# Attention denominators: pair sums gathered by accumulating transfers and counted twice a chunk

### Which function is being tuned?

```python
q = (x @ Wq + bq).reshape(n, H, C)           # n = 4096, H = 4, C = 32
k = (x @ Wk + bk).reshape(n, H, C)
v = (x @ Wv + bv).reshape(n, H, C)
attn = jnp.einsum('nhc,mhc->hnm', q, k) / np.float32(np.sqrt(C))
neg = jnp.where((adj == 0.0)[None], -jnp.inf, attn)
m = jnp.max(neg, axis=-1, keepdims=True)
e = jnp.where(mask[None], 0.0, jnp.exp(neg - m))
denom = jnp.sum(e, axis=-1, keepdims=True)
alpha = e / jnp.where(denom == 0.0, 1.0, denom)
out = jnp.einsum('hnm,mhc->hnc', alpha, v)
...
return beta * x_r + (1.0 - beta) * out       # then a residual and a norm
```

### What does the change do?

- A buffer `E_sum` (4 heads x 512 columns) is added.
- POOL's sum of a pair goes to `E_sum` for pair 0 of a chunk and into the odd tile's slot for the others. The add of pairs 1 to 15 now waits until TensorE has read both tiles (`summed` of the odd tile).
- For pairs 1 to 14 POOL then issues one accumulating transfer for each half, which adds the half's 128x1024 f32 (512 KB) to `E_sum`. Each waits for its own add and for the transfer before it on that half.
- ScalarE may write an odd slot again only when the transfer of the pair two before has landed.
- TensorE counts twice a chunk: once `E_sum`, at tile 1 of the next chunk, and once pair 15, at tile 2. The steps that finish a chunk (copy of the denominators, division, gate, mix, turn, norm, store) move two to four tiles later.

```diff
@@ -665,6 +665,7 @@
 
 
         E = sb("E", [P, 4, HEADS * CHUNK])
+        E_sum = sb("E_sum", [P, HEADS * CHUNK])
         K = sb("K", [P, HEADS, N], F32R)
         QA = sb("QA", [P, HEADS, CHUNK], F32R)
         QB = sb("QB", [P, HEADS, CHUNK], F32R)
@@ -709,6 +710,7 @@
         exp_done = sem("exp_done")
         summed = sem("summed")
         pair_added = sem("pair_added")
+        sum_in = [sem(f"sum_in{s}") for s in range(2)]
         counted = sem("counted")
         sums_read = sem("sums_read")
         denoms_read = sem("denoms_read")
@@ -722,11 +724,12 @@
         y_out = sem("y_out")
 
         PAIRS = NT // 2
+        MOVED = PAIRS - 2
         PREP = HEADS + QT * (HEADS * KC + 1) + 2
         FINISH = 2
 
 
-        DIVIDE_AT, LOGIT_AT, GATE_AT, MIX_AT, XR_AT, TURN_AT, NORM_AT = (4, 5, 6, 8), 9, 10, 12, 13, 14, 16
+        DIVIDE_AT, LOGIT_AT, GATE_AT, MIX_AT, XR_AT, TURN_AT, NORM_AT = (6, 7, 8, 10), 11, 12, 14, 15, 16, 18
 
         def bank(b):
             return psum[:, b * BANK:(b + 1) * BANK]
@@ -819,7 +822,7 @@
                             load_t(c + 1, 0)
                         if t % 2 == 0 and with_prep and quarter_of(c, t // 2):
                             load_q(*quarter_of(c, t // 2))
-                        if with_finish and t == 16:
+                        if with_finish and t == 20:
                             store(c - 1)
 
                 def store(c):
@@ -875,12 +878,23 @@
                             part_ = slice(2 * hp * CHUNK, 2 * (hp + 1) * CHUNK)
 
                             pool.wait_ge(exp_done, HEADS * (NT * c + 2 * q + 1) + 2 * hp + 2)
-                            pool.wait_ge(summed, NT * c + 2 * q + 1)
+                            if q > 0:
+                                pool.wait_ge(summed, NT * c + 2 * q + 2)
+                            elif c > 0:
+                                pool.wait_ge(counted, 2 * (c - 1) + 1)
 
                             pool.wait_ge(mask_t_ready, min(PAIRS * c + q + 3, PAIRS * NC))
                             pool.wait_ge(mask_q_ready, min(4 * (QT * (c + 1) + 1) + q + 2, 4 * NT))
-                            pool.tensor_tensor(E[:, q % 2, part_], E[:, q % 2, part_], E[:, 2 + q % 2, part_], ALU.add)\
+                            dst = E_sum[:, part_] if q == 0 else E[:, 2 + q % 2, part_]
+                            pool.tensor_tensor(dst, E[:, q % 2, part_], E[:, 2 + q % 2, part_], ALU.add)\
                                 .then_inc(pair_added, 1)
+                            if 1 <= q <= MOVED:
+
+                                pool.wait_ge(pair_added, 2 * (PAIRS * c + q) + hp + 1)
+                                if c > 0 or q > 1:
+                                    pool.wait_ge(sum_in[hp], 16 * (MOVED * c + q - 1))
+                                pool.dma_start(E_sum[:, part_], E[:, 2 + q % 2, part_], accum_op=ALU.add)\
+                                    .then_inc(sum_in[hp], 16)
                 rsqrt(pool, LAST_NORMS + 2 + NC - 1, QT)
 
             @block.scalar
@@ -912,7 +926,7 @@
                     act.activation(att[:, :], bank(OUT_BANK), ACT.Copy).then_inc(sums_read, 1)
 
                 def copy_denominators(c):
-                    act.wait_ge(counted, PAIRS * (c + 1))
+                    act.wait_ge(counted, 2 * (c + 1))
                     act.activation(denom[:, :], bank(DEN_BANK), ACT.Copy).then_inc(denoms_read, 1)
 
                 def gate(c, base):
@@ -934,18 +948,23 @@
                             query(c + 1, side_base(c) + 1, 0)
                         if t == 0 and with_finish:
                             copy_sums(c - 1)
-                        if t == 2 and with_finish:
+                        if t == 4 and with_finish:
                             copy_denominators(c - 1)
                         for h in range(HEADS):
                             act.wait_ge(scores_done, HEADS * (NT * c + t) + h + 1)
 
                             q = t // 2
-                            if t % 2 == 0 and h == 0:
-                                at_least(act, counted, PAIRS * c + q - 1)
-                            if t % 2 == 1 and h == 0:
-                                at_least(act, summed, NT * c + t - 3)
-                            if t % 2 == 1 and h % 2 == 0:
+                            if h % 2 == 0 and (t % 2 == 0 or q == 2):
                                 at_least(act, pair_added, 2 * (PAIRS * c + q - 2) + h // 2 + 1)
+                            if t % 2 == 1 and h % 2 == 0 and q != 1:
+
+                                at_least(act, sum_in[h // 2], 16 * (MOVED * c + max(q - 2, 0)))
+                            if t % 2 == 1 and h == 0 and q == 1:
+                                at_least(act, counted, 2 * c)
+                            if t == 1 and h == 0:
+                                at_least(act, summed, NT * c - 2)
+                            if t == 5 and h == 0:
+                                act.wait_ge(summed, NT * c + 2)
                             act.activation(E[:, exp_slot(t), h * CHUNK:(h + 1) * CHUNK], bank(h % 2), ACT.Exp)\
                                 .then_inc(exp_done, 1)
                             if t == 0 and with_prep and h > 0:
@@ -1056,15 +1075,19 @@
                                               start=(t == 0), stop=(t == NT - 1))
                     mm.then_inc(summed, 1)
 
-                def count_pair(c, q):
-
-                    pe.wait_ge(pair_added, 2 * (PAIRS * c + q + 1))
-                    if q == 0:
+                def count(c, part):
+
+                    if part == 0:
+                        for hp in range(2):
+                            pe.wait_ge(sum_in[hp], 16 * MOVED * (c + 1))
                         at_least(pe, denoms_read, c)
+                    else:
+                        pe.wait_ge(pair_added, 2 * PAIRS * (c + 1))
                     for h in range(HEADS):
-                        mm = nc.tensor.matmul(bank(DEN_BANK)[h * C:(h + 1) * C, :], ones[:, :],
-                                              E[:, q % 2, h * CHUNK:(h + 1) * CHUNK],
-                                              start=(q == 0), stop=(q == PAIRS - 1))
+                        src = E_sum[:, h * CHUNK:(h + 1) * CHUNK] if part == 0 else \
+                            E[:, 2 + (PAIRS - 1) % 2, h * CHUNK:(h + 1) * CHUNK]
+                        mm = nc.tensor.matmul(bank(DEN_BANK)[h * C:(h + 1) * C, :], ones[:, :], src,
+                                              start=(part == 0), stop=(part == 1))
                     mm.then_inc(counted, 1)
 
                 def body(c, with_prep, with_finish):
@@ -1090,10 +1113,8 @@
                         sum_values(c, t - 1)
                         j = sides(items[3:5], c, base, j)
 
-                        if t % 2 == 1 and t > 1:
-                            count_pair(c, (t - 3) // 2)
-                        elif t == 1 and with_finish:
-                            count_pair(c - 1, PAIRS - 1)
+                        if t in (1, 2) and with_finish:
+                            count(c - 1, t - 1)
                         j = sides(items[5:], c, base, j)
 
                 pe.wait_ge(keys_split, HEADS * NC)
@@ -1106,7 +1127,8 @@
                     body(c, True, True)
                 body(NC - 1, False, True)
                 sum_values(NC - 1, NT - 1)
-                count_pair(NC - 1, PAIRS - 1)
+                for part_ in range(2):
+                    count(NC - 1, part_)
                 base = side_base(NC - 1) + FINISH
                 finish = [item for items in side_order(False, True) for item in items]
                 sides(finish, NC, base, 0)
```

### What does the profiler show before the change?

How to read it: one execution, slowest core, us unless ns; L and a number is a source line. 1 busy time by engine, 2 the same in 40 slices (tenths; PEclk the granted TensorE clock), 3 DMA queues, 4 the chain that set the end, 5 groups by cost and what they waited for, 6 DMA issues and landing times. The chain is left out here.

```text
span 3126.0 us, 41892 instructions
## 1 busy us (share of the span) xinstructions
PE 2957.2 (95%) x13414; PEld 1823.8 (58%) x13536; DVE 2453.2 (78%) x3700; ACT 1738.5 (56%) x1877; POOL 1450.8 (46%) x823
## 2 busy tenths in 40 slices
PE   7999999999999998989988889999999999999997
PEld 6788777787787776668876434333433333333432
DVE  6888887888888977788888987786868687777821
ACT  5676666666665665657654214544444444544464
POOL 4445544555564434345544105444444445454564
PEclk9999999999999999999999769999999999999998
DMA  9999999999988786779984233233323324232220
GB/s 358 354 348 342 335 342 326 342 341 339 346 331 308 282 302 243 253 276 359 355 293 170 74 109 120 99 109 108 112 96 105 115 82 139 82 126 94 80 76 24
DMA packets 134505, 679.72 MB, mean 217 GB/s; under 512 B 13088, under 2 KB 18592, under 8 KB 68768
## 3 DMA queue, kind: packets, MB, share of 16 engines
q1 hardware_dynamic: 132640, 675.33, 60.1%
q10 hardware_dynamic: 1664, 1.72, 0.2%
HBM read 674.90 MB, written 2.10 MB: 217 GB/s over the span
## 5 line engine op out<-in xcount | busy, mean ns | idle before, releaser
L550 DVE TENSOR_TENSOR adj_lo<-raw,adj_hi 128x2048 fp32r<-128x2048 f32 x512 | 1201.2, 2367 | 237.6 <-ACT adj_hi L370 233.4
L370 ACT ACTIVATE adj_hi<-raw 128x2048 fp32r<-128x2048 f32 x512 | 978.3, 1916 | 479.7 <-DMA raw<-adj_t_dram 307.3
L882 POOL TENSOR_TENSOR E<-E 128x1024 f32<-128x1024 f32 x256 | 603.5, 2377 | 743.0 <-DVE mask_q L1148 628.3
L949 ACT ACTIVATE E<-psum 128x512 f32<-128x512 f32 x1024 | 577.1, 596 | 579.5 <-PE psum L1045 520.3
L1170 DVE CUSTOM_DVE_ANT_0 masked<-psum,mask_q 128x512 bf16<-128x512 f32 x1024 | 658.2, 687 | 158.0 <-PE psum L1010 157.3
L450 PE MATMUL psum<-adj_hi,x_hi 128*128 128x512 f32 x2048 | 587.5, 409 | 37.3 <-POOL x_lo L333 20.6
L457 PE MATMUL psum<-adj_lo,x_hi 128*128 128x512 f32 x2048 | 557.5, 394 | 16.3 <-DVE adj_lo L550 16.0
L1045 PE MATMUL psum<-QB,K 98*128 98x512 f32 x1024 | 561.8, 584 | 2.1 <-ACT E L949 2.1
L453 PE MATMUL psum<-adj_hi,x_lo 128*128 128x512 f32 x2048 | 557.4, 395 | 2.6 <-issue 2.6
L450 PEld LDWEIGHTS psum<-adj_hi,x_hi 128*128 128x128 f32 x2048 | 387.8, 192 | 146.4 <-issue 38.0
L457 PEld LDWEIGHTS psum<-adj_lo,x_hi 128*128 128x128 f32 x2048 | 387.0, 190 | 107.1 <-DVE adj_lo L550 25.9
(11 more groups left out here) (139 smaller groups left out, 1818.7 us busy)
## 6 DMA issues: line engine op xcount, KB each, us to landing
raw<-adj_t_dram SPq DMA_DIRECT2D x448, 1024.0 KB, 7.0
raw<-adj_dram SPq DMA_DIRECT2D x64, 1024.0 KB, 6.9
raw_q<-adj_dram SPq DMA_DIRECT2D x128, 512.0 KB, 4.7
raw_t<-adj_t_dram SPq DMA_DIRECT2D x128, 512.0 KB, 3.7
out_dram<-y SPq DMA_DIRECT2D x8, 256.0 KB, 2.5
w_sb<-weights_dram ACTq DMA_DIRECT2D x1, 960.0 KB, 9.1
X<-x_dram SPq DMA_DIRECT2D x1, 256.0 KB, 3.0
rows<-bias_rows_dram ACTq DMA_DIRECT2D x3, 64.0 KB, 11.2
```

The lines of the kernel that those rows point to most:

```text
L370: act.activation(adj_hi[:, slot, :], raw[:, slot, :], ACT.Copy, **sums)\
L550: nc.vector.tensor_tensor(adj_lo[:, slot, :], raw[:, slot, :], adj_hi[:, slot, :].bitcast(F32), ALU.subtract)\
L882: pool.tensor_tensor(E[:, q % 2, part_], E[:, q % 2, part_], E[:, 2 + q % 2, part_], ALU.add)\
L949: act.activation(E[:, exp_slot(t), h * CHUNK:(h + 1) * CHUNK], bank(h % 2), ACT.Exp)\
```

### How long did it take before?

| what | value |
|---|---|
| time, median of 3 runs | 3127.83 us (3127.15 to 3133.25) |
| the profiled execution: time, span | 3127.81 us, 3126.0 us |
| busy over the span: PE, DVE, ACT, POOL | 2957.2, 2453.2, 1738.5, 1450.8 us |
| mean busy share of the DMA engines, attention stage | 0.28 to 0.34 in most windows of 100 us, 0.17 in the last chunk |

### Faster or slower?

The kernel now needs 1.9% more time.

| kernel | median us | ratio to before, 95% interval |
|---|---|---|
| before | 3128.5 (4 runs) | 1 |
| changed | 3189.6 (3185.9 to 3195.8, 4 runs) | 1.0194 (1.0172 to 1.0217) |

The change costs 61 us; the two executions that were profiled are 58 us apart. From the page of the changed kernel: engine totals, the slices of clock and DMA share, the head of the chain that ended last, and two DMA lines (KB each, us to landing).

What follows compares the result with a forecast made beforehand. The prediction took TensorE's fixed order of work to bound the attention stage. From 3127.8 us it took 73 for removed counts, added 10 for the last chunk and 8 for first-count stalls: 3073 us, range 3020 to 3190.

Steps and rivals of the forecast that it cites:

- the counts bound the stage, and that taking them out pays: Attention stage: TensorE's order sets the time; removing 98 counts (104 us) in the first seven chunks returns 73 us.
- the wait for the transfers is nearly hidden in the first seven chunks: ScalarE's odd slots: some 11 us available, 4.7 for adds, about 6 left for issue and landing, taken as 6 to 7.
- The last chunk and the first counts: Last chunk: its counts' 15 us lost to waiting, some 10 us more; each chunk's first count stalls 1 us, adding 8.
- The other side that I named: Odd-slot wait: accumulating halves taking 12 us or more set a pair at about 12 us, giving 3280 us; slower 0.27.

### Why was the prediction wrong?

I forecast 3073 us, faster; the kernel took 3189.6 us. **The main cause: ScalarE may write an odd slot of exponentials only after an accumulating transfer that reads it has landed, and that landing comes too late. It waits 208.6 us for it, TensorE waits behind ScalarE, and this costs about 86 us: with the same 224 transfers taken from a buffer that nobody writes, so that ScalarE need not wait, the kernel took 3103.7 instead of 3189.6 us.**

The whole account, each step between two measured kernels (a difference is good to some 8 us):

| step | kernel | us |
|---|---|---|
| before | 16 counts a chunk | 3130.2 |
| 14 of 16 counts gone, adds in the old place | no transfers | 3033.5 (-97) |
| adds later, into the odd slot | no transfers | 3053.5 (+20) |
| transfers issued, 64 KB, ScalarE does not wait | transfers read V, which nobody writes | 3081.5 (+28) |
| their size 512 KB | transfers read V, as above | 3103.7 (+22) |
| ScalarE waits for the landing | the changed kernel | 3189.6 (+86) |

- **That the counts bound the stage, and that taking them out pays: right, and undersized.** The 112 counts of 1.06 us are 119 us. I gave 73 us in the first seven chunks and nothing in the last; without transfers 97 us came. VectorE, then busy 79 to 89 of 100 us, let them through.
- **That the wait for the transfers is nearly hidden in the first seven chunks: the step that failed.** I counted 11 us from a pair's first add to ScalarE's need of the odd slot, took off 4.7 us for the two adds, and had about 6 us left for issue and landing, which I put at 6 to 7. The landing was about that; the time left for it was not. I took the two adds as one piece, but POOL adds, issues, adds and issues. For the 104 pairs whose transfers an odd slot of the same chunk waits for, the second half's transfer is issued 6.4 us after the first add starts, and ScalarE is ready to write there after 10.6 us (medians of the changed kernel's trace). That leaves 4.2 us, and no accumulating transfer of 512 KB landed in less than 4.4. These second halves took 6.4 us in the median, and 50 of the 104 took 7 us or more; one issued at 2124.97 us took 7.9, beside the end of the first half, the first half of the next pair and two mask loads. So the wait is the rule and not a rare tail: ScalarE waited for 76 of these second halves, 188.0 us, and for only 9 first halves, 20.6 us. I put 10 us on it, all in the last chunk, where it was 35.3 us of waiting; the first seven chunks, where I put nothing, had 173.3 us. With half the bytes the second half was issued as late (6.4 us), landed in 4.0 us in the median, and ScalarE's wait fell to 109.8 us and the time to 3105.1 us. That is 84 us for half of the wait and half of the traffic, more than in proportion. The longest wait fell from 5.2 to 3.8 us.
- **A lower clock was in no term.** TensorE's mean granted clock from 1848 to 2960 us was 0.99 before and 0.95 after, and in the second window of 5 us from one 4.8 us wait of ScalarE on it was 0.56. With ScalarE's wait taken out it was 0.98. So a long pause is paid twice, as idle time and as slower matmuls after it, and this is inside the 86 us; how much of them it is was not separated.
- **The move of the adds was not priced.** The diff makes POOL wait until TensorE has read the odd tile too. With no transfers at all, that move alone took the kernel from 3033.5 to 3053.5 us. VectorE's small operation on the row maxima, 0.17 us in the median before and 1.6 us after, and its mask compares stand beside the adds more often; that the 20 us come through them is argued, not shown.
- **The transfers' side costs were not priced.** POOL's issue takes 0.88 us and pushes its next add back: with transfers of 64 KB that nobody on ScalarE waits for, 28 us. At 512 KB it was 22 us more: the DMA engines' share rose from 0.42 to 0.81, mask loads landed 0.6 to 0.7 us later in the median, and POOL waited 60.1 us for the transfer before. The last wait was only 10.0 us in the changed kernel, so part of the 22 us may belong to the test alone, and the 86 us would then be low. What in the 28 us is the issue itself and what the later second add was not separated.
- **The last chunk and the first counts.** I put 10 us on the last chunk; its exponentials took 134.5 us instead of 119.7. The miss lies before it: the first seven chunks took 1157.7 us instead of 1124.4, where I had them 73 us shorter. Of the stall of 1 us at each chunk's first count, 8 us in all, the trace has one such wait, 5.9 us, at the end.
- **The other side that I named**, 3280 us if a transfer took 12 us or more, has the right wait, but by a typical landing that never came: they took 4.4 to 9.7 us, and a pair of tiles in the first seven chunks took 10.3 us instead of 10.0, not 12. That 3189.6 us lies just inside my range of 3020 to 3190 is luck: it is the sum of terms that I had not priced, some for and some against the change.

Taking V as the source changes where the transfer reads as well as who waits; the run with half the bytes kept the real source and the wait, and agrees in direction.

### What carries over to other kernels?

When work is handed from a bound engine to transfers, price the wait by the last piece: when it is issued, after all adds and issues ahead of it, and how long it takes beside the pieces and loads that are then in flight. A median over all pieces hides this: here it was 5.3 us, and half of the second halves took 7 or more. Read in which buffer the engine that feeds the bound one next writes, and ask who still reads it. And a step that comes later in an idle engine's order, as the adds here, can still hit the ones beside it.

### What did the runs show of the hardware?

- An accumulating transfer from SBUF to SBUF over 128 partitions, from its issue on GpSimd to landing, at the least and in the median: 64 KB 2.3 and 2.4 us, 256 KB 3.2 and 3.6, 512 KB 4.4 and 5.3. GpSimd's issue was 0.88 us whatever the size.
- By the share of the DMA engines' time from 2300 to 2900 us, 51.95 MB accumulated took 45.0% and 61.52 MB of plain loads and stores 31.3%: 1.7 times as much time a byte.
- The Trainium skill, "DMA: Bandwidth & Descriptors", section "Anatomy of one DMA — SWDGE (gpsimd) path", fits 2.0 us plus bytes over 436 GB/s to transfers issued from GpSimd; by that 512 KB would be an estimated 3.2 us. No accumulating transfer of 512 KB here was below 4.4 us, with loads beside it, so the fit is too low for them; the measurement decides.
- A VectorE operation on 4 values a partition took up to 2.96 us where GpSimd's add of 128x1024 values stood beside it; its least was 0.17 us. VectorE's custom operation on 128x512 scores from PSUM kept its 0.69 us.
- After the 29 longest of 85 waits of ScalarE (up to 5.2 us each, 122 us together) TensorE's granted clock was 0.69 on average over the next 5 us, after the 56 shorter ones 0.96.
